# Slots of the last phase in five buffers, weights of the ungated experts' phases in six copies

**Profiler page.** How to read it: one execution, slowest core, us unless ns; L and a number is a source line. 1 busy time by engine, 2 the same in 40 slices (tenths; PEclk the granted TensorE clock), 3 DMA queues, 4 the chain that set the end, 5 groups by cost and what they waited for, 6 DMA issues and landing times. The chain is left out here.

```text
span 1679.3 us, 47977 instructions
## 1 busy us (share of the span) xinstructions
PE 1368.5 (81%) x16850; PEld 1144.5 (68%) x16850; DVE 1071.5 (64%) x3213; ACT 762.0 (45%) x2095; POOL 633.8 (38%) x861
## 2 busy tenths in 40 slices
PE   5999499699999999998599953534992999998465
PEld 4877389577777787776389733534991777777454
DVE  5888553366667667766467477753554899986433
ACT  3655155244444444443146425412441888886121
POOL 2455500413232442513500267572006456543344
PEclk9999699899999999999699975756996999998698
DMA  9940111344433400000123253111322211110231
GB/s 335 377 155 16 40 50 50 114 180 172 172 153 144 156 22 20 30 5 14 34 78 103 70 150 106 59 52 59 94 80 61 86 39 49 45 46 27 81 81 50
DMA packets 122329, 153.49 MB, mean 91 GB/s; under 512 B 24415, under 2 KB 106339, under 8 KB 116593
## 3 DMA queue, kind: packets, MB, share of 16 engines
q1 hardware_dynamic: 106480, 121.77, 21.7%
q0 software_dynamic: 13024, 27.46, 5.4%
q10 hardware_dynamic: 2592, 1.20, 0.3%
HBM read 68.28 MB, written 82.53 MB: 90 GB/s over the span
## 5 line engine op out<-in xcount | busy, mean ns | idle before, releaser
L251 POOL DMA_INDIRECT slots<-carried,dest x160 | 156.8, 980 | 62.3 <-issue 44.8
L1828 PEld LDWEIGHTS l1a_t_ps<-l1a_ctx,s_l1a_w_k 128*128 128x128 f32 x1024 | 118.4, 194 | 25.1 <-issue 25.1
L1828 PE MATMUL l1a_t_ps<-l1a_ctx,s_l1a_w_k 128*128 128x128 f32 x1024 | 124.3, 281 | 0.0
L1818 PE MATMUL l1a_vo_ps<-s_l1a_w_v,l1a_ctx 128*64 128x512 f32 x512 | 116.9, 599 | 0.0
L516 POOL DMA_INDIRECT l3a_y_back<-answers,back x64 | 64.2, 1003 | 135.6 <-DMA answers<-y_sb 119.5
L2727 ACT ACTIVATE l3a_probs<-l3a_s_ps,l3a_least 128x128 f32<-128x128 f32 x384 | 102.3, 406 | 2.0 <-DVE l3a_least L2801 1.9
L1927 ACT ACTIVATE l1a_kt<-l1a_t_ps,s_l1a_null_k 128x512 f32<-128x512 f32 x64 | 44.0, 687 | 129.3 <-PE l1a_t_ps L1828 129.3
L241 POOL TENSOR_SCALAR carried<-carried,mean_var,rstd 128x128 f32<-128x128 f32 x96 | 84.2, 884 | 5.2
L2619 PEld LDWEIGHTS l3a_t_ps<-ident,l3a_probs 128*128 128x128 f32 x512 | 60.6, 149 | 36.2 <-issue 21.0
L2720 ACT ACTIVATE l3a_pt<-l3a_t_ps 128x512 f32<-128x512 f32 x128 | 71.2, 607 | 27.2 <-PE l3a_t_ps L2619 26.5
L2801 DVE TENSOR_REDUCE l3a_least<-l3a_s_ps 128x8 f32<-128x1024 f32 x64 | 74.8, 1210 | 8.9 <-PE l3a_s_ps L2632 8.8
(11 more groups left out here) (465 smaller groups left out, 3854.5 us busy)
## 6 DMA issues: line engine op xcount, KB each, us to landing
last_slots<-l1a_zeros SPq DMA_DIRECT2D x33, 1064.0 KB
slots<-l0a_zeros SPq DMA_DIRECT2D x8, 2112.0 KB, 13.6
xs<-slots SPq DMA_DIRECT2D x181, 64.0 KB
answers<-y_sb SPq DMA_DIRECT2D x43, 256.0 KB, 2.4
xs<-last_slots SPq DMA_DIRECT2D x39, 133.0 KB
l0a_ctx<-in_ctx_t SPq DMA_DIRECT2D x32, 128.0 KB, 7.0
l1a_ctx<-in_ctx_t SPq DMA_DIRECT2D x32, 128.0 KB
l2d_ctx<-in_ctx_tok SPq DMA_DIRECT2D x8, 512.0 KB, 5.5
```

What stands on the lines that cost most here:

```text
L251: core.nc.gpsimd.indirect_dma_start(core.table[:, :], bass.IndirectOffsetOnAxis(ap=core.dest[:, k, i:i + 1], axis=0), self.sent_rows[:, i, ...
L1818: mm = mmul(vo_ps[h * S:(h + 1) * S, b, :, :], ctx_sb[:, i % SLOTS, half, b * S:(b + 1) * S], io["w_v"][:, half, h * 512:(h + 1) * 512], s ...
L1828: mm = mmul(bank_of("keys", i, half)[:, c * P:(c + 1) * P], io["w_k"][:, part, col:col + P], ctx_sb[:, i % SLOTS, part, :], start=(part == ...
```

**Timings so far.**

| what | value |
|---|---|
| median of 3 runs | 1686.64 us (1682.18 to 1687.12) |
| profiled execution, its own time | 1681.1 us |
| profiled execution, span of the trace | 1679.3 us |
| TensorE busy with matmuls | 1368.5 us, 81% of the span |
| VectorE busy | 1071.5 us, 64% |
| ScalarE busy | 762.0 us, 45% |
| GpSimd busy | 633.8 us, 38% |
| mean granted TensorE clock | 0.903 of full speed |

**Reference program.**

```python
def _L3_ffn_ref(x, Wr, br, W1, b1, W2, b2):
    B, S, D, H, E = (4, 256, 128, 256, 8)
    tokens = x.reshape(-1, d)
    logits = tokens @ Wr + br
    probs = jax.nn.softmax(logits, axis=-1)
    expert = jnp.argmax(probs, axis=-1)
    max_prob = jnp.take_along_axis(probs, expert[:, None], axis=-1)
    h = jax.nn.relu(jnp.einsum('td,edh->teh', tokens, W1) + b1[None])
    y = jnp.einsum('teh,ehd->ted', h, W2) + b2[None]
    out = jnp.take_along_axis(y, expert[:, None, None], axis=1)[:, 0, :]
    return (out * max_prob).reshape(x.shape)
...
x = x + _L0_ffn_ref(_layernorm(x, axis=-1), ...)
...
x = x + _L3_ffn_ref(_layernorm(x, axis=-1), ...)
```

**Patch.** The last phase holds five groups of slots in `xs`, with a semaphore for each, in place of three. Both ungated phases hold six tiles' weights in `w_here` in place of four. VectorE takes the two further tiles' weights at the start of the phase, after it has copied out group 0 and ahead of the second part of the biases. The semaphores that counted the scatters to the output and the clearing of the last table are given up; `gathered` and `slots_cleared` count these too, from where they stand.

```diff
 SLOT_BUFS = 3
+LAST_SLOT_BUFS = 5
...
-    sp.dma_start(core.xs[:, s % SLOT_BUFS, t, :], core.table[bass.ds(row, P), :])\
-        .then_inc(core.slots_in[s % SLOT_BUFS], 16)
+    sp.dma_start(core.xs[:, s % core.slot_bufs, t, :], core.table[bass.ds(row, P), :])\
+        .then_inc(core.slots_in[s % core.slot_bufs], 16)
...
 PLAIN_HIDDEN = 4
+PLAIN_WEIGHTS = 6
...
-        w_here = sb("w_here", [P, PLAIN_HIDDEN, words])
+        w_here = sb("w_here", [P, PLAIN_WEIGHTS, words])
...
             def weights(i):
-                dve.wait_ge(done["projected"], at["projected"] + i - PLAIN_HIDDEN + 1)
+                dve.wait_ge(done["projected"], at["projected"] + i - PLAIN_WEIGHTS + 1)
...
                 if s >= 2:
-                    dve.wait_ge(core.out_sent[s % 2], s // 2 * GT * 16)
+                    dve.wait_ge(core.gathered[s % 2], sent[s % 2] + s // 2 * GT * 16)
...
             for i in range(PLAIN_HIDDEN - 1):
                 weights(i)
             xs_out(0)
+            for i in range(PLAIN_HIDDEN - 1, PLAIN_WEIGHTS - 1):
+                weights(i)
             biases(link, GT, tiles)
...
             for i in range(tiles):
-                if i + PLAIN_HIDDEN - 1 < tiles:
-                    weights(i + PLAIN_HIDDEN - 1)
+                if i + PLAIN_WEIGHTS - 1 < tiles:
+                    weights(i + PLAIN_WEIGHTS - 1)
...
             def load(s):
-                sp.wait_ge(done["xs_turned"], at["xs_turned"] + s - SLOT_BUFS + 1)
-                if out is not None and s >= SLOT_BUFS:
-                    sp.wait_ge(done["answered"], at["answered"] + group_end(s - SLOT_BUFS))
+                sp.wait_ge(done["xs_turned"], at["xs_turned"] + s - bufs + 1)
+                if out is not None and s >= bufs:
+                    sp.wait_ge(done["answered"], at["answered"] + group_end(s - bufs))
...
-            for s in range(1, min(SLOT_BUFS, groups)):
+            for s in range(1, min(bufs, groups)):
                 load(s)
...
-            sp.wait_ge(core.last_cleared, LAST_CLEAR * 16)
+            sp.wait_ge(core.slots_cleared, (NE + LAST_CLEAR) * 16)
...
+                core.slot_bufs = LAST_SLOT_BUFS if cfg.times_prob else SLOT_BUFS
```

More of the change, by code:

```diff
@@ L981, in plain_experts_phase @@
     words = chunks * P
+    bufs = core.slot_bufs
     done, at = core.expert_signals.done, core.expert_signals.at()
     stored = list(core.stored_before)
-    slot_loads = list(core.slot_loads_before)
+    slot_loads, sent = list(core.slot_loads_before), list(core.gathers_before)
     route_steps = [0]
@@ L994, in plain_experts_phase @@
         hits = sb("hits", [P, TILES, NE])
-        odds = sb("odds", [P, SLOT_BUFS, GT, NE]) if out is not None else None
+        odds = sb("odds", [P, bufs, GT, NE]) if out is not None else None
         odds_sum = sb("odds_sum", [P, GT]) if out is not None else None
@@ L1019, in slots_there @@
         def slots_there(s):
-            return slot_loads[s % SLOT_BUFS] + (s // SLOT_BUFS * GT + group_end(s) - s * GT) * 16
+            return slot_loads[s % bufs] + (s // bufs * GT + group_end(s) - s * GT) * 16
         block = local.enter_context(nc.Block())
@@ L1029, in turn_slots @@
                 n = min(GT, tiles - s * GT)
-                pe.wait_ge(core.slots_in[s % SLOT_BUFS], slots_there(s))
+                pe.wait_ge(core.slots_in[s % bufs], slots_there(s))
                 pe.wait_ge(done["xs_ready"], at["xs_ready"] + s - 1)
                 for t in range(n):
-                    mm = nc.tensor.transpose(x_ps[:, s % 2, t * P:(t + 1) * P], xs[:, s % SLOT_BUFS, t, normed],
+                    mm = nc.tensor.transpose(x_ps[:, s % 2, t * P:(t + 1) * P], xs[:, s % bufs, t, normed],
                                              core.ident[:, :])
@@ L1044, in project @@
                     mm = mmul(h_ps[:, i % PLAIN_HIDDEN, c * P:(c + 1) * P],
-                              w_here[:, i % PLAIN_HIDDEN, c * P:(c + 1) * P],
+                              w_here[:, i % PLAIN_WEIGHTS, c * P:(c + 1) * P],
                               xs_t[:, s % 2, t * P:(t + 1) * P], start=True, stop=True)
@@ L1089, in odds_of @@
                 act_eng.wait_ge(done["gap_ready"], at["gap_ready"] + s + 1)
-                to = odds[:, s % SLOT_BUFS, 0:group_end(s) - s * GT, :]
+                to = odds[:, s % bufs, 0:group_end(s) - s * GT, :]
                 A.activation(to, to, ACT.Exp).then_inc(done["fn_ready"], 1)
@@ L1124, in weights @@
             def weights(i):
-                dve.wait_ge(done["projected"], at["projected"] + i - PLAIN_HIDDEN + 1)
+                dve.wait_ge(done["projected"], at["projected"] + i - PLAIN_WEIGHTS + 1)
                 begin = nc.vector.value_load(core.owner_in[0:1, i:i + 1], min_val=0, max_val=(NE - 1) * words)
-                V.tensor_copy(w_here[:, i % PLAIN_HIDDEN, :], io["w_in"][:, bass.ds(begin, words)])\
+                V.tensor_copy(w_here[:, i % PLAIN_WEIGHTS, :], io["w_in"][:, bass.ds(begin, words)])\
                     .then_inc(done["w_here"], 1)
@@ L1153, in gaps @@
             def gaps(s):
-                dve.wait_ge(core.slots_in[s % SLOT_BUFS], slots_there(s))
-                n, b = group_end(s) - s * GT, s % SLOT_BUFS
+                dve.wait_ge(core.slots_in[s % bufs], slots_there(s))
+                n, b = group_end(s) - s * GT, s % bufs
                 V.tensor_tensor(odds[:, b, 0:n, :], xs[:, b, 0:n, 2 * D:2 * D + NE],
@@ L1214, in _ @@
                                              y_sb[:, s % 2, t * P:(t + 1) * P], None, bounds_check=B * S - 1,
-                                             oob_is_err=False).then_inc(core.out_sent[s % 2], 16)
+                                             oob_is_err=False).then_inc(core.gathered[s % 2], 16)
         @block.sync
@@ L1230, in _ @@
             for s in range(groups):
-                if s + SLOT_BUFS < groups:
-                    load(s + SLOT_BUFS)
+                if s + bufs < groups:
+                    load(s + bufs)
                 if out is not None:
@@ L1243, in _ @@
             for b in range(2):
-                sp.wait_ge(core.out_sent[b], sum(16 for i in range(tiles) if i // GT % 2 == b))
+                sp.wait_ge(core.gathered[b], sent[b] + sum(16 for i in range(tiles) if i // GT % 2 == b))
     if plugs:
@@ L1251, in plain_experts_phase @@
     for s in range(groups):
-        core.slot_loads_before[s % SLOT_BUFS] += min(GT, tiles - s * GT) * 16
+        core.slot_loads_before[s % bufs] += min(GT, tiles - s * GT) * 16
     core.expert_signals.phase_ends({
@@ L1767, in clear_last @@
                 sp.dma_start(core.last_slots.rearrange("(p k r) w -> p k (r w)", p=P, r=8)[:, k, :], zeros[:, :])\
-                    .then_inc(core.last_cleared, 16)
+                    .then_inc(core.slots_cleared, 16)
             for i in range(TILES):
@@ L2775, in _ @@
                 arrivals.gather(pool, i + Y_BUFS)
-            pool.wait_ge(core.last_cleared, LAST_CLEAR * 16)
+            pool.wait_ge(core.slots_cleared, (NE + LAST_CLEAR) * 16)
             for j in range(-4, TILES + 1):
@@ L2917, in program @@
         core.stored_before = [0, 0]
-        core.slots_in = [ctx.enter_context(nc.semaphore(f"slots_in_{b}")) for b in range(SLOT_BUFS)]
-        core.slot_loads_before = [0] * SLOT_BUFS
+        core.slots_in = [ctx.enter_context(nc.semaphore(f"slots_in_{b}")) for b in range(LAST_SLOT_BUFS)]
+        core.slot_loads_before = [0] * LAST_SLOT_BUFS
         core.gathered = [ctx.enter_context(nc.semaphore(f"gathered_{b}")) for b in range(Y_BUFS)]
@@ L2924, in program @@
         core.last_slots = nc.dram_tensor("last_slots", (NE * REGION, CARRIED), F32).ap()
-        core.last_cleared = ctx.enter_context(nc.semaphore("last_cleared"))
-        core.out_sent = [ctx.enter_context(nc.semaphore(f"out_sent_{b}")) for b in range(2)]
         io = {}
@@ L2993, in program @@
                 core.table = core.last_slots if cfg.times_prob else core.slots
-                core.xs = both.enter_context(nc.sbuf_tensor(f"xs_{p}", [P, SLOT_BUFS, GT, core.table.shape[1]], F32))
+                core.slot_bufs = LAST_SLOT_BUFS if cfg.times_prob else SLOT_BUFS
+                core.xs = both.enter_context(nc.sbuf_tensor(f"xs_{p}", [P, core.slot_bufs, GT, core.table.shape[1]], F32))
                 got, held = ready[p]
```

**Forecast.** The prediction took the last phase's ring of slot loads as the bound, then a close race of TensorE and GpSimd. 1686.6 - 29 (last phase) - 2 (first layer's experts) = 1655.6, rounded to 1656 us, range 1647 to 1667.

**After the run.** New time over old: 0.9754, so faster.

The kernel now takes 1645.28 us (median of 4 runs, 1640.87 to 1647.67), against 1686.88 us before (4 runs in the same session, 1682.18 to 1689.21): a ratio of 0.9754, 95% interval 0.9724 to 0.9784. The profiled execution took 1644.55 us, its trace spans 1642.8 us, and the mean granted TensorE clock is 0.905.

A forecast was written before the change was run, and what follows sets the result against it.

The forecast's parts named there:

- the ring of slots: Last phase: load, turn, copy out, answer, load takes 10.4 us a group; five buffers stop it setting the pace.
- The further weights: Both ungated phases: more copies of weights let VectorE answer a group without holding TensorE up; no separate size for the last phase.
- the last phase's gain: Last phase, groups 3 to 9: 7 x (10.4 - 5.8) = 32 us, less 3 us, giving 29 us.
- The group after the change: Last phase: 5.8 us a group, from TensorE's 5.6 us and GpSimd's 5.2 us, as three engines will not mesh perfectly.
- TensorE's own work: Last phase: four tiles take 5.1 us, and a turn of some 0.5 us makes 5.6 us a group.
- The half microsecond: Last phase: TensorE's turn of a group, put at some 0.5 us on top of 5.1 us for four tiles.
- The group before: Last phase with three buffers: a group costs 10.4 us, mostly latency, as no load overlaps the next.
- the 3 us taken off: Last phase: 32 us cut to 29, as the first group waited less and the end may run against GpSimd's scatters.
- the forecast was 2 us: First layer's experts: of 4.9 us that TensorE waited for weights, perhaps 2 us comes back.
- the later biases: First layer's experts: the rest of TensorE's 4.9 us wait for weights, beyond 2 us regained, goes to these.
- The feared rival: Last phase: scatters' landing holds VectorE as long as slots did, early copies hold up biases; 1688 us, no separate chance given.

**Why the prediction was right in its mechanism and too cautious in its sum.**

The forecast was 1656 us, from 1647 to 1667; measured were 1645.28 us, 1.7 us below that range. The direction and the mechanism held, the gain was under-sized: 31 us forecast, 41.6 us between the medians.

The main cause of the gain: in the last phase two loops held the groups at 10.0 us, one inside the other, and the change opened both. The outer is the ring of slots: a load waits for an answer that VectorE gives only after copying out the group two further on. With three buffers that group is the last one loaded, so no load overlaps the next, and TensorE waited for the landing before each group. The inner is TensorE and VectorE working in turns, because the weights that TensorE needs next are taken only after the answers. With five buffers of slots alone a group took 7.34 us and the kernel 1666.74 us; with six copies of weights alone 9.97 us and 1679.42 us; with both 5.32 us and 1645.28 us. In the last phase the buffers alone save 104.2 - 85.7 = 18.5 us, the weights alone 0 to 1 us (103.1 us, where two traces of the unchanged kernel have 104.2 and 103.1), and the weights on top of the buffers another 85.7 - 71.0 = 14.7 us.

TensorE's clock is not the main cause. In the two traces of the unchanged kernel six groups opened at the full clock and took 9.60 to 10.19 us, and four opened at the low one and took 10.24 to 10.82 us (the interval up to the last group, which has three tiles, left aside).

Point by point:

- The ring sets the pace, and two more groups in hand take it off the path: right. Its 10.0 us pay for N - 2 groups where there are N buffers, so four buffers would allow 5.0 us, under the 5.2 to 5.3 us that TensorE and GpSimd need; with four buffers and six copies a group took 5.31 us and the kernel 1644.77 us, the same as with five. The Trainium skill, "Trainium Kernel Development and Optimization", section Best Practices, advises to double-buffer so that transfers overlap with compute. Here three buffers still left TensorE standing for 2.2 to 2.9 us ahead of each of six groups, since the answer that frees a buffer came two groups late, and the measurement decides how many are needed.
- The further weights let VectorE answer without holding TensorE up: right, and worth more than the forecast's wording gave away, since with four copies the pace stopped at 7.34 us.
- The step that failed is the size of the last phase's gain: 29 us in the sum, 104.2 - 71.0 = 33.2 us in the traces. The group after the change was put at 5.8 us: 5.6 for TensorE's own work, and a little more "as the three engines will not mesh perfectly". They mesh: 5.32 us a group, with TensorE busy for 31.7 of the 31.9 us of six groups at a granted clock of 1.00. So TensorE's work too was put about 0.3 us too high, from two tiles that took 2.55 us. The half microsecond that it holds for turning a group over was not in the rows it was read from, which show 1.13 us at the low clock; after the change it took 0.44 us. The group before was put at 10.4 us, read from one group that opened at the low clock; the seven average 69.8 / 7 = 9.97. These two errors cancel by luck: 7 x (10.4 - 5.8) = 32.2 us, measured 69.8 - 37.1 = 32.7. What is left is the 3 us taken off because the first of the seven had waited less and the end might run against the scatters. The first took 9.62 us before, which the average already holds, and the part ahead of group 2 and the tail after the transposes of group 9 each stayed within about 0.3 us of before, so nothing had to come off.
- In the first layer's experts the forecast was 2 us; the traces have 96.1 us before and 93.6 after, and 92.0 to 92.1 in the two other kernels with six copies: 2.5 to 4 us of the 4.9 that TensorE had waited for weights. In the trace of after, the longer one, TensorE's granted clock was 0.74 from 253.5 to 260 us, where the kernel with three buffers and six copies had 1.00 at the same work: an estimated 6.5 x 0.26 = 1.7 us. The forecast sent the rest of the 4.9 us to the later biases. What the trace of after shows is two further waits for copied groups, 0.82 and 1.80 us, where VectorE came to the copying only after another piece of that phase's work (`l0f_cube`, `l0f_wrap`) and a tile's weights.
- Of the 10.6 us that the gain was under-sized by, 33.2 - 29 = 4.2 lie in the last phase and 0.5 in the first layer's experts. The traces account for 33.2 + 2.5 = 35.7 of their difference of 36.5 us, which leaves 0.8 to other phases. The medians differ by 5.1 us more than the traces, and the profiled execution of before, at 1681.1 us, lay 5.8 us under the median of its session. Executions of the unchanged kernel ranged from 1674.43 to 1690.35 us. These 5.1 us, nearly half of the miss, aren't put down to any phase, and their cause stays open. Starting from the 1683.38 us that 19 runs of the unchanged kernel gave in a later session, the gain would be 38.1 us.
- The feared rival, that the landing of the scatters would hold VectorE as long as the slots had, appears only at the very end: VectorE waited for it twice, 4.2 us in total (after, waits, 1622 to 1643 us: total us, times, longest us), and from there on GpSimd never stood longer than 0.44 us between two scatters.

```profile
DVE l3f_to_row L1168 <- DMA out<-y_sb,l3f_to_row: 4.2, 2, 3.2
```

What sets the pace now is read from the trace alone and was not tried. TensorE has next to no gap, and GpSimd has little more: its 39 scatters start from 1588.22 to 1638.30 us, one every 1.32 us, where 0.98 us of work and 0.30 us of issue make 1.28 (after, timeline, first and last scatter):

```profile
1588.22 1.00 POOL L1218 DMA_INDIRECT out<-y_sb,l3f_to_row  x1 [24.89 <-DVE y_sb L1175]
...
1638.30 0.99 POOL L1218 DMA_INDIRECT out<-y_sb,l3f_to_row  x1 [0.30 <-issue]
```

So by this estimate a faster TensorE alone would gain little: from the first scatter to the last, 38 x 1.28 = 48.6 us of the 50.1 are GpSimd's own.

**What to carry to other kernels.**

Count a ring before sizing it: find what frees a buffer, how many groups later that comes, and divide the ring's time by the buffers that remain; stop adding where the quotient falls below what the busiest engine needs. These runs show the quotient itself with three buffers, 10.0 us; with four and five they show only that the ring was no longer the limit. Where two waits stand in one group, look for nested loops: here the weights alone saved 0 to 1 us of that phase, the buffers alone 18.5, both together 33.2, so effects of parts measured alone must not be added. Once the loops are open, start from the busiest engine's time for the pace; here three engines ran side by side at 5.32 us a group, of which TensorE was busy for 5.28. And read a steady interval from several groups: one group gave 10.4 us, seven gave 9.97.

**What was not expected of the hardware.**

In the kernel before, TensorE also lost its clock in some of the waits for slots. The busy time of each engine by stretch (columns: us; PE, PEld, DVE, ACT, POOL busy and instructions; granted clock; DMA share; GB/s), before:

```profile
1636.40:1639.06 2.66, 0.18 (x3) 0.00 (x1) 0.00 (x0) 0.15 (x1) 0.91 (x1) 0.94 0.61 154
1639.06:1642.10 3.04, 3.04 (x14) 3.04 (x15) 1.82 (x8) 0.74 (x3) 0.00 (x0) 0.50 0.00 0
1642.10:1643.50 1.40, 1.32 (x11) 1.13 (x10) 0.69 (x3) 0.62 (x2) 0.64 (x1) 0.97 0.00 0
```

After an idle stretch of 2.5 us TensorE worked for 3.0 us at 0.50, the 1.2 GHz level, and then near the full 2.4 GHz. The four transposes that open such a group took 1.12 us in place of 0.60, and they lie on the ring; of the six groups from 3 to 8 four opened so, and two took 0.66 us. After the change, from group 3 on, the clock stays up (the same view):

```profile
1595.38:1600.65 5.27, 5.24 (x46) 5.05 (x45) 3.38 (x13) 2.66 (x10) 3.92 (x5) 1.00 0.59 165
1616.75:1622.04 5.29, 5.29 (x46) 5.12 (x45) 3.49 (x13) 2.53 (x9) 3.89 (x5) 1.00 0.16 49
```

The Trainium skill, "TensorE: Matmul & The Clock Gate", Part 1, states that an idle array falls to 1.2 GHz and that activity brings it back to 2.4 GHz. Both levels are in these rows. With six copies of weights and three buffers, where the idle stretch was 4.7 us, the fall was the same: 3.04 us at 0.50. With five buffers and four copies, TensorE idle for 1.0 us at a time, the group from 1610.62 to 1618.28 us ran at 1.00.

How long TensorE stood does not decide it alone. In the first trace of the unchanged kernel the group at 1649.42 us opened with transposes of 1.12 us after TensorE had stood 2.32 us; in its second trace one opened with 0.66 us after 2.75 us, and the granted clock was 1.00 from 1620.54 to 1623.60 us (second trace, timeline, line 1033):

```profile
1620.54 0.66 PE L1033 MATMUL l3f_x_ps<-ident,xs 128*128 128x128 f32 x4 [2.75 <-DMA xs<-last_slots]
```

In the first layer's experts the clock fell after a wait of 1.80 us in the kernel after, and in the kernel with three buffers and six copies it stayed at 1.00 after one of 1.79 us. What does decide it isn't shown by these runs.
